# Reading the edge counts back during the counting, and a projection that does not wait for the stored transposes

## What was changed

The reads of count tiles 0 to 8 are issued by SyncE within the counting, from bucket 28 on, each after a wait for the stores of the buckets that it covers; tile 9 is read in `turn_counts` as before. The tiles that `turn_counts` uses (`far`, `as_bc`, `tc_out`, `tc_cnt`) get fixed places in SBUF, which the counting's `xt_hi` and `xt_lo`, now laid out last, share with `tc_cnt`; so the first read also waits for the encoder's last product. SyncE no longer waits for the stores at the end of `turn_counts`; ScalarE waits for them in `project`, ahead of its first copy. `pj_held` keeps the projection's tiles off the space that is still being stored.

```diff
...
+        behind = nc.sbuf_base
+        assert behind % 32 == 0
+        far = nc.alloc_sbuf_tensor_at("far", [P, NT, N], BF16, offset=behind)
+        as_bc = nc.alloc_sbuf_tensor_at("as_bc", [P, 2, N], F32, offset=behind + AS_AT)
+        cntt_out = nc.alloc_sbuf_tensor_at("tc_out", [P, NT, N], U16, offset=behind + CNTT_AT)
+        cnt = nc.alloc_sbuf_tensor_at("tc_cnt", [P, NT, SQ * SW], F32, offset=behind + CNT_AT)
...
-        xt_hi = sb("enc_xt_hi", [128, KD, NPAD], F32R)
-        xt_lo = sb("enc_xt_lo", [128, KD, NPAD], F32R)
...
+        xt_at = nc.sbuf_base
+        xt_hi = sb("enc_xt_hi", [128, KD, NPAD], F32R)
+        xt_lo = sb("enc_xt_lo", [128, KD, NPAD], F32R)
+        assert xt_at <= behind + CNT_AT and behind + CNT_AT + 4 * NT * SQ * SW <= nc.sbuf_base + 4 * 2 * D
...
                     sp.dma_start(cnt_dram[i * 128:(i + 1) * 128, :], cnt_sb[:, k, :]).then_inc(stored[k], 16)
+                    for j in COUNTS_AT.get(i, ()):
+                        last = (P * (j + 1) - 1) // BD
+                        sp.wait_ge(acc_full, NBLK * KD)
+                        sp.wait_ge(stored[0], 16 * (last // 2 + 2))
+                        sp.wait_ge(stored[1], 16 * ((last + 1) // 2 + 1))
+                        load_counts(sp, j, cnt, cnt_dram, cnt_in)
...
+AS_AT = 25024
+CNTT_AT = 35040
+CNT_AT = 60064
+COUNTS_AT = {28: (0, 1), 29: (2, 3), 30: (4, 5), 31: (6,), 33: (7,), 37: (8,)}
+
+
+def load_counts(sp, j, cnt, cnt_dram, cnt_in):
+
+    rows = cnt_dram.rearrange("(d q) w -> d (q w)", q=SQ)
+    for r0, r1 in PARTS:
+        sp.dma_start(cnt[r0:r1, j, :], rows[j * P + r0:j * P + r1, :]).then_inc(cnt_in[j], 16)
+
+
+def turn_counts(nc, sem, ident, cnt_dram, cnt, cnt_in, far, out, stored, cntt_dram, as_dram, as_bc, as_in):
...
-        cnt = sb("tc_cnt", [P, NT, SQ * SW], F32)
-        out = sb("tc_out", [P, NT, N], U16)
         ps = ctx.enter_context(nc.psum_tensor("tc_ps", [P, 6, 512], F32))
-        cnt_in = [sem(f"tc_in{j}") for j in range(NT)]
         looped = sem("tc_looped")
         turned = sem("tc_turned")
         copied = sem("tc_copied")
-        stored = sem("tc_stored")
...
-                rows = cnt_dram.rearrange("(d q) w -> d (q w)", q=SQ)
-                for j in range(NT):
-                    for r0, r1 in PARTS:
-                        sp.dma_start(cnt[r0:r1, j, :], rows[j * P + r0:j * P + r1, :]).then_inc(cnt_in[j], 16)
+                load_counts(sp, NT - 1, cnt, cnt_dram, cnt_in)
...
                     sp.wait_ge(copied, 3 * b + 6)
                     for r0, r1 in PARTS:
                         sp.dma_start(turned_rows[r0:r1, :, a * P:b * P], out[r0:r1, :, a * P:b * P]).then_inc(stored, 16)
-                sp.wait_ge(stored, 3 * PARTED)
...
-        w = sb("pj_w", [128, RING, D], F32)
+        held = sb("pj_held", [128, CNTT_AT // 2], BF16)
         w1_hi = sb("pj_w1_hi", [128, KD, D], F32R)
         w1_lo = sb("pj_w1_lo", [128, KD, D], F32R)
+        w = sb("pj_w", [128, RING, D], F32)
...
                 act.wait_ge(ones_made, 1)
+                act.wait_ge(cntt_stored, 3 * PARTED)
                 for l in range(L):
                     for t in range(NT):
                         copy_h(l, t)
...
```

More of the change, by code:

```diff
@@ L159, in count_and_encode @@
 def count_and_encode(nc, sem, ident, src, dst, cnt_dram, x_dram, w_dram, b_dram, wg_dram, a_src_dram, a_dst_dram, as_dram,
-                     src_score, src_score2, dst_score, x1_stack):
+                     src_score, src_score2, dst_score, x1_stack, cnt_in):
     RING = 3
@@ L653, in _ @@
                             keep_scores()
-        return x1_hi, x1_lo, w_hi, w_lo
-def turn_counts(nc, sem, ident, cnt_dram, far, cntt_dram, as_dram, as_bc, as_in):
+        return x1_hi, x1_lo, w_hi, w_lo, far, as_bc, cnt, cntt_out
+AS_AT = 25024
[7 more added lines that the diff above has]
+def turn_counts(nc, sem, ident, cnt_dram, cnt, cnt_in, far, out, stored, cntt_dram, as_dram, as_bc, as_in):
     with ExitStack() as ctx:
-        sb = lambda name, shape, dt: ctx.enter_context(nc.sbuf_tensor(name, shape, dt))
-        cnt = sb("tc_cnt", [P, NT, SQ * SW], F32)
-        out = sb("tc_out", [P, NT, N], U16)
         ps = ctx.enter_context(nc.psum_tensor("tc_ps", [P, 6, 512], F32))
-        cnt_in = [sem(f"tc_in{j}") for j in range(NT)]
         looped = sem("tc_looped")
@@ L720, in _, with project @@
                                            ACT.Copy).then_inc(copied, 1)
-def project(nc, sem, ident, w_dram, x1_hi, x1_lo, w0_hi, w0_lo, far, h_dram, as_dram, dd_dram, dst_score, as_bc, as_in):
+def project(nc, sem, ident, w_dram, x1_hi, x1_lo, w0_hi, w0_lo, far, h_dram, as_dram, dd_dram, dst_score, as_bc, as_in, cntt_stored):
     RING = 3
@@ L1986, in first_sem @@
                     return first_sems[-1]
-                x1_hi, x1_lo, w0_hi, w0_lo = count_and_encode(nc, first_sem, ident, src, dst, cnt_dram, x, w_ah, b_ah, w_gat, a_src, a_dst,
-                                                              as_dram, src_score, src_score2, dst_score, x1_stack)
+                cnt_in = [sem(f"tc_in{j}") for j in range(NT)]
+                cntt_stored = sem("tc_stored")
+                as_in = [sem("as_in0"), sem("as_in1")]
+                x1_hi, x1_lo, w0_hi, w0_lo, far, as_bc, cnt, cntt_out = count_and_encode(nc, first_sem, ident, src, dst, cnt_dram, x, w_ah, b_ah, w_gat, a_src, a_dst,
+                                                              as_dram, src_score, src_score2, dst_score, x1_stack, cnt_in)
                 nc.clear_and_free_semaphores(first_sems)
@@ L1994, in _ @@
                         pass
[L1995 to L1998, removed]
+                turn_counts(nc, sem, ident, cnt_dram, cnt, cnt_in, far, cntt_out, cntt_stored, cntt_dram, as_dram, as_bc, as_in)
+                project(nc, sem, ident, w_gat, x1_hi, x1_lo, w0_hi, w0_lo, far, h_dram, as_dram, dd_dram, dst_score, as_bc, as_in, cntt_stored)
             attend(nc, sem, h_dram, cntt_dram, dd_dram, src_score, src_score2, agg_dram)
```

## The program it belongs to

```python
src = concatenate([edge_index[0], arange(N)]); dst = concatenate([edge_index[1], arange(N)])
x1 = relu(layernorm(x) @ W_ah + b_ah)                      # 1250 x 768
def gat_conv(x, src, dst, W, a_src, a_dst, b):             # three of them, H = 4 heads, C = 192
    h = (x @ W).reshape(N, H, C)                           # the projection
    e = leaky_relu((h * a_src).sum(-1)[src] + (h * a_dst).sum(-1)[dst], 0.2)
    m = segment_max(e, dst)                                # needs: which counts are zero
    p = exp(e - m[dst])
    out = segment_sum(p / segment_sum(p, dst)[dst] * h[src], dst)   # needs: the counts, turned
    return out.reshape(N, H * C) + b
x = x + relu(concatenate([relu(gat_conv(x1, ...)) for each layer]) @ W_out + b_out)
x = x + mixture_of_experts(layernorm(x))
```

## Where the time went without the edit

| what | value |
|---|---|
| median of three runs | 1714.42 us |
| the profiled execution | 1714.1 us, span 1712.4 us |
| TensorE busy over the span | 1370.9 us (80%) |
| VectorE busy over the span | 1103.6 us (64%) |
| DMA, mean over the span | 101 GB/s |
| last bucket copied by ScalarE (L493) | starts at 349.8 us |
| reads of the count tiles (L678) | issued from 353.4 us |
| VectorE idle until a count tile had landed | 24.3 us in 10 waits |
| stores of the turned counts (L686) | issued from 368.6 to 393.3 us |
| SyncE waiting for those stores at the end of the block | 4.6 us |
| the projection's last row maxima (L864) | 581.8 us |

### Profiler output for the unedited kernel

The page is one execution under the profiler, slowest core; times in us unless marked ns, Lnnn a source line. Parts: engine busy times, 40 slices in busy tenths (PEclk is TensorE's granted clock), DMA queues, the critical chain, the costliest instruction groups (busy, mean ns, idle before and its releaser), DMA issues. The chain is left out here.

```text
span 1712.4 us, 22112 instructions
## 1 busy us (share of the span) xinstructions
PE 1370.9 (80%) x7252; PEld 1213.9 (71%) x7253; DVE 1103.6 (64%) x2075; ACT 469.1 (27%) x836; POOL 198.6 (12%) x297
## 2 busy tenths in 40 slices
PE   2878998756999849999999983999986137878875
PEld 1335665246999849999999983899983125878765
DVE  6777776536999659899899943333324778344542
ACT  2011111131221234554555433322202200333421
POOL 3001001100000000000000003000000400334443
PEclk9557998667999969999999995999995555889997
DMA  7001232175443296522122017612104303255442
GB/s 199 11 19 47 87 92 65 52 191 148 154 133 92 76 228 161 148 75 82 53 75 82 23 45 210 163 56 60 49 9 138 110 2 95 74 193 172 153 147 73
DMA packets 82433, 173.01 MB, mean 101 GB/s; under 512 B 16212, under 2 KB 45136, under 8 KB 80848
## 3 DMA queue, kind: packets, MB, share of 16 engines
q1 hardware_dynamic: 57656, 116.15, 23.5%
q10 hardware_dynamic: 18692, 32.71, 6.9%
q0 software_dynamic: 6000, 23.05, 4.1%
HBM read 128.32 MB, written 49.99 MB: 104 GB/s over the span
## 5 line engine op out<-in xcount | busy, mean ns | idle before, releaser
L1092 PE MATMUL at_acc<-at_h,at_q 125*125 125x193 f32 x2400 | 396.0, 329 | 30.2 <-DVE at_q L1048 18.2
L1092 PEld LDWEIGHTS at_acc<-at_h,at_q 125*125 125x125 f32 x2400 | 395.1, 189 | 31.1 <-issue 18.4
L999 ACT ACTIVATE at_e<-at_e,src_score 125x1250 f32<-125x1250 f32 x120 | 160.6, 1338 | 183.6 <-DVE at_e L1036 183.4
L1036 DVE SCALAR_TENSOR_TENSOR at_e<-at_d_bc,src_score 125x1250 f32<-125x1250 f32 x120 | 181.3, 1513 | 29.4 <-DMA at_d_bc<-dd_dram 29.4
L1048 DVE SCALAR_TENSOR_TENSOR at_q<-at_e,at_cntt 125x1250 f32<-125x1250 f32 x120 | 174.3, 1453 | 6.4 <-DMA at_cntt<-cntt_dram 5.8
L864 DVE CUSTOM_DVE_ANT_0 pj_junk<-as_bc,far 125x1250 bf16<-125x1250 f32 x120 | 166.8, 1454 | 14.9 <-PEq L672 14.9
L395 PE MATMUL ps_c<-b1h,a1h 125*128 x476 | 148.8, 456 | 33.2 <-DVE b1h L579 29.4
L395 PEld LDWEIGHTS ps_c<-b1h,a1h 125*128 x476 | 53.4, 117 | 113.4 <-issue 91.2
L1255 PE MATMUL mx_acc<-mx_w_hi,mx_emb_hi 128*125 128x384 f32 x360 | 95.3, 346 | 3.4 <-DVE mx_emb_lo L1206 2.3
L1137 POOL TENSOR_TENSOR mx_w_lo<-mx_w,mx_w_hi 128x768 fp32r<-128x768 f32 x9 | 19.3, 2145 | 660.7 <-ACT mx_w_hi L1186 660.7
L579 DVE TENSOR_TENSOR b1h<-cols_q,col_t 125x1252 f16 x119 | 95.8, 805 | 0.0
(11 more groups left out here) (295 smaller groups left out, 2353.4 us busy)
## 6 DMA issues: line engine op xcount, KB each, us to landing
ex_w<-in_w_dram SPq DMA_DIRECT2D x16, 1152.0 KB, 6.7
at_d_bc<-dd_dram SPq DMA_DIRECT2D x12, 1093.8 KB
h_dram<-pj_ht ACTq DMA_DIRECT2D x30, 337.8 KB
agg_dram<-at_agg SPq DMA_DIRECT2D x12, 840.0 KB
mx_a_in<-agg_dram ACTq DMA_DIRECT2D x30, 336.0 KB
enc_w<-in_W_dram SPq DMA_DIRECT2D x24, 384.0 KB, 3.0
mx_w<-in_W_out_dram SPq DMA_DIRECT2D x18, 384.0 KB, 3.6
at_h<-h_dram ACTq DMA_DIRECT2D x2, 3377.5 KB
```

Of the source, the lines that this page charges most:

```text
L999: act.activation(e[:, T % EB, :], e[:, T % EB, :], ACT.Exp, bias=src_score2[:, l, i, h:h + 1]).then_inc(e_made, 1)
L1036: dve.scalar_tensor_tensor(out=e[:, T % EB, :], in0=d_bc[:, n % 2, 0, :], scalar=src_score[:, l, i, h:h + 1], in1=d_bc[:, n % 2, 1, :], op ...
L1092: last = pe.matmul(acc[:, bank(n, b), o * CH:(o + 1) * CH], q[:, T % QB, j * P:(j + 1) * P], h_sb[:, (l * NT + i) * H + h, :], start=(i == ...
```

## Measured

Faster: a run takes 1.3% less time than it did.

The changed kernel takes 1691.78 us (median of 4 runs, 1691.23 to 1693.31) against 1714.72 us for the kernel before in the same comparison (1713.85 to 1715.27). The ratio is 0.9868, with a 95% interval of 0.9851 to 0.9885: 22.9 us less. The profiled execution took 1691.23 us, its span is 1689.5 us.

The account below looks back on a forecast made before the run. The prediction took DMA to bound the kernel between the last count bucket and the projection. Early reads and the barrier freed from the stores start the projection 23 us earlier: 1714.4 - 23 gives 1691 us, range 1686 to 1698.

Parts of the forecast that it names:

- The bound: Last count bucket to projection: bound by DMA, share 0.97 then 0.86, at 237 and 230 GB/s; no engine over 60% busy.
- The reads under the counting: Nine of ten count-tile reads (5.6 MB, about 24 us) moved under counting; later stores and weight loads should still land in time.
- strongest counter-case: Counting: reads block small stores and weight loads, giving back 24 us plus late stores, about 1717 us; chance of slower 0.02.
- The start of the projection: End of turning stage: projection begins near 375 us instead of 398.4, 23 us earlier.
- the sum: Turning stage: begins near 354 us, last copy near 373, last two stores issued, projection near 375.
- The first transpose: Start of turning stage: turning can begin near 354 us, where the first transpose started at 358.5 before.
- The last copy: Last copy out of PSUM in turning: near 373 us, three or four slow tiles at 2.46 us, others about 1.5.
- The tail: End of turning: last two stores still to issue between last copy near 373 us and projection near 375.
- The projection's first copy: Start of projection: it waits for the stores, which land near 378 us, before its product is ready.
- What was behind: Everything behind the projection's start shifts alike, by 23 us.

## Review

### Why the prediction was right

- **The bound was named rightly.** The prediction put the turning stage down to its 11 MB of transfers. With all reads left in the stage and only the wait for the stores moved, the DMA engines had a share of 1.00 over 37.6 us and the kernel took 1708.6 us (ratio 0.9971); with nine of ten reads moved under the counting and the wait kept, it took 1696.6 us (ratio 0.9907). With both undone and only the new placing in SBUF kept, it took 1713.2 us, as before within the noise. The early reads are the main cause of the gain: they shorten the time from the last bucket's copy to the projection from 48.5 to 27.5 us. Moving the wait for the stores is worth another 3.8 us once the reads are early (27.5 to 23.7 us), and 7.0 us if they are not (48.5 to 41.5 us): both parts together give 24.8 us, less than the 21.0 and 7.0 us summed.
- **The reads under the counting cost nothing, as forecast.** The 40 bucket copies took 290.0 us from first to last against 290.4 us before, and the copies of buckets 29 and 30, with reads issued behind each, stayed 7.7 us apart (7.6 us before). The prediction's strongest counter-case, that a batch of reads holds up the small stores and weight loads on its queue and so the counting, was half true: the three weight loads issued behind reads landed in 8.1 us each, where the same three took a median of 2.9 us before. But each was asked for three buckets ahead of its use, and VectorE's waits on the split weights came to 19.9 us in 6 waits in both kernels.
- **The start of the projection: forecast near 375 us, measured 374.3.** That the sum came out so close is in part luck, as its terms were off in both directions. The first transpose was at 354.9 us, where 354 was said. The last copy was to come near 373 us, with three or four tiles at the low clock and 1.5 us for each of the others; it ended at 370.4 us, 2.6 us early. The first six copies (two tiles) began 4.2 us before the seventh, and the other 24 copies, eight tiles, took 10.02 us, 1.25 us a tile. ScalarE made those 24 without a pause and ended 1.7 us after the last transpose, so there its copies seem to have set the pace rather than the transposes; no run tests that.
- **The tail was there, and twice as long as the sum gave.** The prediction had 2 us from the last copy to the projection, in which the last two stores were to be issued; it took 3.9 us. SyncE needed 3.31 us to issue them, with earlier stores still moving (DMA share 0.98), and the block ended 0.5 us behind it. These 1.9 us too many offset most of the 2.6 us by which the last copy was early. With those two stores issued in the next block the projection began 3.6 us sooner after counting, and the kernel took 1685.3 us (ratio 0.9837, 0.9803 to 0.9871, which overlaps that of the change, 0.9851 to 0.9885).
- **The projection's first copy lost nothing to the stores, as forecast.** They were to land near 378 us, before the first product. That copy was released by the product, at 382.5 us. When SyncE still waited for the stores, they landed 4.0 us after the last issue; by the same distance, an estimate, they landed here near 377.8 us.
- **What was behind moved with the start.** The 24.1 us by which the projection's first row maximum came earlier became 25.3 us at the first product of the attention (612.3 to 587.0 us), 24.1 us at its last (1020.0 to 995.9 us), and 22.9 us at the end. So the shift stayed within 1.2 us of that. The time forecast was 1691, the time measured 1691.8 us.

### What to carry to other kernels

Where a stage begins by reading what an earlier stage wrote, look at the DMA share of both. Here a stage at 0.97 stood behind one at 0.23 (0.15 in the last 61 us, where the reads went), and could give its reads to it, tile by tile, as soon as each tile's sources have landed. The buffers must be free by then, so the placing in SBUF decides how early that can begin: here the space was shared with the encoder's input, and the first read had to wait for the encoder's last product. Then see what ends the block: a wait for stores is better put at the next user of their space, and the issue of the last stores, 3.31 us here with other stores still moving, costs time too as long as it stands before the barrier.

### What the hardware showed that was not expected

- **A DMA can take many microseconds to issue when others are under way.** One issue of the turned stores took up to 13.0 us before the change, where ten reads of count tiles and the score rows were issued ahead of it, up to 2.96 us after it, and as little as 0.30 us. The section "Issuing engines are not separate DMA queues" of the Trainium skill's page "DMA: Bandwidth & Descriptors" says that the sequencer's time to initiate a DMA "is usually small relative to the DMA itself". These runs show a case where it is not small: 21.66 us of issuing for 3.1 MB of stores, with a DMA share of 1.00, in the kernel that read all counts in the turning stage and did not wait for the stores. What holds the issue is not shown; the traces show only that it took longest with the most transfers ahead of it.
- **The idle time at the end of the block also cost clock, up to a point.** After 5.8 us without a matmul, TensorE began the projection at a granted clock of 0.57 over 3.8 us, 0.50 for the first 3.0 of them; after 2.2 us without one, in the kernel with the last stores moved, it began at 1.00. The Trainium skill's page "TensorE: Matmul & The Clock Gate", in its "Part 1: The HAM clock gate", gives the same two levels of 1.2 and 2.4 GHz and ties them to how busy the engine has been; the traces agree. The table has the time from the projection's first product to the start of the last one that uses the tile `enc_w_hi`, in which the first and the third layer's weights lie; that is nearly the whole projection, one trace for each kernel:

| us without a matmul before the projection | in the kernel | those products, us |
|---|---|---|
| 2.2 | with the last stores issued in the projection | 191.2 |
| 5.8 | with the change | 192.5 |
| 7.4 | with all reads in the turning stage, no wait | 193.6 |
| 9.7 | with early reads, the wait kept | 193.8 |
| 13.4 | before | 193.6 |

So the shorter idle time gave the change about 1 us more, and moving the last stores another 1.3 us, but between 7.4 and 13.4 us of idle time no difference shows.
